# Causal mask of the transposed attention scores: from a TensorE product added in PSUM to a bitwise AND on VectorE

## The chip, the cores and the metric

One Trainium2 chip, one program on all 8 of its cores. Each core computes half of the rows of one of four batch elements: cores 2b and 2b+1 share batch element b, one takes the even rows and one the odd rows (`parity`). No core talks to another. The time of an execution is the device time of its slowest core, in microseconds (us). Before the change: 142.09 us, the median of 3 runs (141.01 to 142.3).

## The reference, cut to what matters

```
x = L0_attention(x, ctx, key mask); layernorm            # 154 keys from ctx
scores = einsum("bqhd,bkhd->bhqk", Q, Kp) / sqrt(8)      # self attention, 16 heads of 8
mask = jnp.tril(jnp.ones((Sq, Sk), bool))
scores = jnp.where(mask, scores, -jnp.inf)
a = jax.nn.softmax(scores, axis=-1)
o = einsum("bhqk,bkhd->bqhd", a, V); @ wo + bo; x = layernorm(x + o)
x = layernorm(x + cross_attention(x, ctx))               # 154 keys from ctx again
x = layernorm(x + moe(x))                                # 8 experts, top 2, gelu, width 512
```

Four batch elements of 512 rows and 128 features, all in float32.

## The kernel before, in words

A core works in six units: units 0 and 1 are layer 0 (the first attention) for 256 rows each, which cover all 512 rows of its batch element, since the self attention needs all keys. Units 2 and 3 are the self attention (layer 1) for the core's own two tiles of 128 rows: unit 2 looks at 256 keys, unit 3 at 512. Units 4 and 5 are the cross attention (layer 2) for the same two tiles, and the experts follow them.

The 16 heads stand in 4 groups of 4. Each head's queries and keys lie in a strip of 32 partitions (`q_stack`, `k_self`), of which a spare row carries minus the maximum of the head's scores. One unit of attention is:

* `a` steps: TensorE makes scores with queries on partitions into one of two banks (`A_BANKS`), VectorE takes the maximum of each row into `neg_max` (`maxima`; in the self attention with a mask added by the same instruction). In the self attention a step is one head strip: 512 columns, as 2 groups of 256 keys in unit 2 and one group of 512 keys in unit 3.
* `max` steps: TensorE transposes `neg_max`, VectorE adds it into `q_stack` (`add_max`).
* `b` steps: TensorE makes the scores a second time, transposed (keys on partitions), with the maximum already taken off, into one of two banks (`B_BANKS`); ScalarE writes their exponential to `probs` (`exp`). Unit 2 has 8 such steps, unit 3 has 16, each 128x512.
* `av` steps: TensorE multiplies `probs` with the values (and a column of ones, which gives the sum). Then `o` (ScalarE copies the bank), `turn`, `turn back`, `y`, `norm`: division by the sum, output product, residual and layer norm.

Before the change the causal mask of the transposed scores is a product: `mask_b` multiplies `ident16` (128x128, bfloat16) with `causal` (128x256, bfloat16, 0 or -1e38) into the b bank with `start=i == 0`, and the score products of `strip_b` are added to it. Only the last 256 columns of a group can hold masked pairs, so that is two products for each b step of unit 2 (two groups) and one for each of unit 3: 2x8 + 16 = 32 products. `ident16` and `causal` are made by two copies on GpSimd at the start, once the `masks` transfer has landed.

The order of all work is written out by hand in lists of tokens, one list for each engine: `ORDER_TEXT` (TensorE), `VECTOR_TEXT`, `SCALAR_TEXT`, `POOL_TEXT`. Each engine goes through its own list strictly in order and waits on semaphores that count the steps of the others. A token such as `b.2.0.1` is kind, unit, group and item. `spin.n.i` stands for n products on a zero tile (`warm`, 128x128, bfloat16) whose result nobody reads. `strips_together` joins neighbouring a and b steps whose strips and banks differ, so that their products run in different strips of the array side by side. `EMPTIED` and `JOB_BANKS` deal two further banks in turn to all other TensorE steps. `PROB_SLOTS` is 3: the first b step of a group waits until the `av` that read its slot three groups earlier is done.

Of the kernel before, what the change touches and what calls it, by code (L numbers as in the profile page):

```python
# [15 lines left out]
BF16 = mybir.dt.bfloat16  # L16
# [106 lines left out]
def kind(step):  # L123
    return step[0]
# [34 lines left out]
b.3.3.0 b.3.3.3 a.4.1.1 a.4.1.0 max.4.2 av.3.2 av.3.3 max.4.1 b.4.0.1 b.4.0.0 turn.3 a.4.3.0 a.4.3.1 b.4.1.0 b.4.2.0
turn_back.3 av.4.0 max.4.3 b.4.1.1 b.4.2.1 y.3 b.4.3.0 b.4.3.1 av.4.1 av.4.2 av.4.3 norm.3 turn.4 proj.q.5 turn_back.4  # L160
spin.12.33 y.4 spin.2.34 spin.2.35 q_stack.5.0 a.5.0.0 norm.4 spin.9.36 a.5.1.1 a.5.3.1 logits.0 h.0.2 spin.4.37
a.5.3.0 a.5.1.0 a.5.0.1 a.5.2.1 h.0.1 h.0.0 out.0.2 h.0.3 max.5.0 a.5.2.0 out.0.1 b.5.0.1 b.5.0.0 max.5.1 max.5.3
out.0.3 share_turn.0 max.5.2 b.5.3.0 b.5.1.0 av.5.0 b2.0 b.5.2.1 b.5.2.0 h.0.5 b.5.1.1 b.5.3.1 out.0.0 h.0.4 av.5.1
av.5.2 av.5.3 h.0.7 turn.5 out.0.5 turn_back.5 h.0.6 y.5 out.0.4 out.0.6 norm.5 out.0.7 logits.1 h.1.1 h.1.2 h.1.3
out.1.1 h.1.5 h.1.0 out.1.2 h.1.4 h.1.6 out.1.3 share_turn.1 out.1.0 b2.1 out.1.5 h.1.7 out.1.4 out.1.6 out.1.7
top_two.0 share.0 acc.0.0 acc.0.1 acc.0.2 acc.0.3 acc.0.4 acc.0.5 acc.0.6 acc.0.7 end.0 top_two.1 share.1 acc.1.0
acc.1.1 acc.1.2 acc.1.3 acc.1.4 acc.1.5 last.0 acc.1.6 acc.1.7 end.1 last.1 o.0 o.1 o.2 o.3 o.4 o.5
# [10 lines left out]
select.k.1 select.k.0 key_mask proj.k.ctx0 select.q.1 proj.q.0 k_stack.ctx0.0 ones.ctx0 k_stack.ctx0.1 a.0.1.2 a.0.1.0  # L178
a.0.1.1 a.0.0.2 proj.q.1 a.0.2.2 a.0.0.1 max.0.1 a.0.0.0 a.0.3.1 a.0.3.2 max.0.0 a.0.2.1 a.0.2.0 proj.k.ctx2 a.1.3.2
a.0.3.0 max.0.2 a.1.1.0 a.1.3.0 ones.ctx2 a.1.0.2 max.0.3 a.1.1.1 a.1.1.2 max.1.1 a.1.0.1 a.1.0.0 a.1.3.1 max.1.0  # L180
a.1.2.2 turn.0 a.1.2.0 max.1.3 a.1.2.1 y.0 max.1.2 norm.0 proj.q.2 proj.k.self0 k_stack.ctx2.0 turn.1 a.2.0.0 a.2.0.3
k_stack.ctx2.1 a.2.0.2 a.2.0.1 ones.self0 y.1 max.2.0 norm.1 a.2.1.1 a.2.1.0 proj.k.self1 proj.q.3 a.2.1.2 a.2.1.3
max.2.1 a.3.0.1 a.3.0.0 a.3.1.1 a.3.0.2 a.3.0.3 a.3.1.0 max.3.0 a.3.1.3 a.3.3.0 a.3.1.2 turn.2 a.3.2.0 max.3.1 a.3.3.3
a.3.2.1 y.2 a.3.2.3 norm.2 a.3.2.2 max.3.2 proj.q.4 a.3.3.1 a.3.3.2 a.4.0.0 max.3.3 a.4.0.1 a.4.2.1 a.4.2.0 max.4.0
a.4.1.1 a.4.1.0 max.4.2 max.4.1 turn.3 a.4.3.0 a.4.3.1 max.4.3 y.3 norm.3 turn.4 proj.q.5 y.4 norm.4 a.5.0.0 a.5.1.1
logits.0 a.5.3.1 a.5.3.0 a.5.1.0 a.5.0.1 top_two.0 share.0 max.5.0 a.5.2.1 a.5.2.0 max.5.1 max.5.3 share_turn.0
max.5.2 b2.0 acc.0.0 acc.0.1 acc.0.2 acc.0.3 turn.5 y.5 norm.5 acc.0.4 logits.1 acc.0.5 acc.0.6 acc.0.7 end.0
# [1147 lines left out]
```

## Time and profile before

| | |
|---|---|
| median of 3 runs | 142.09 us |
| the profiled execution | 141.92 us |
| span of its slowest core (core 6), first to last instruction | 140.1 us |
| spans of the 8 cores | 138.8 to 140.1 us |
| TensorE busy | 129.1 us in 1349 instructions |
| VectorE busy | 82.7 us in 305 |
| ScalarE busy | 82.0 us in 209 |
| GpSimd busy | 28.2 us in 56 |

The difference of 1.8 us between the profiled execution's time and its span lies around the first and last instruction. Busy TensorE includes the time in which a product runs out of the array while the next already streams, so neighbouring products overlap in it; the distance from the start of one to the start of the next is in the chain of waits. Layer 0 fills about 0 to 42 us, units 2 and 3 about 42 to 84 us, units 4 and 5 with the experts the rest.

### The profile page before, as it was taken

The numbers are of one execution on the slowest core, as the hardware profiler recorded it, in microseconds if no ns is written. First come the engines' busy times: TensorE is split into PE (matmuls) and PEld (weight loads), VectorE is DVE, ScalarE is ACT, GpSimd is POOL, SyncE is SP. The second block draws the span as 40 slices with busy tenths as digits, with TensorE's granted clock in tenths as the row PEclk, the third lists the DMA queues.
The fourth block names the chain that finished last, engine by engine and source line by source line (L and its number), as shares of the span: only waits on it lengthen the run. The fifth ranks groups of instructions, "written<-read, shape, count | busy, mean of one in ns | idle before, by whom it ended". The sixth has DMA issues, their size and how long they took to land.

```text
span 140.1 us, 3632 instructions; the slowest of 8 cores (138.8 to 140.1 us)
## 1 busy us (share of the span) xinstructions
PE 129.1 (92%) x1349; PEld 108.3 (77%) x1349; DVE 82.7 (59%) x305; ACT 82.0 (59%) x209; POOL 28.2 (20%) x56
## 2 busy tenths in 40 slices
PE   7899999999998999889999999879999999899970
PEld 7798897676586777657778688667998988899970
DVE  2659996587337987567974545447762413670462
ACT  4458594884865247463577547437586873578130
POOL 8705723002200340000040000124400002630001
PEclk9999999999999999999999999999999999999999
DMA  4289889981000000000000000000000000000000
GB/s 88 50 133 333 194 255 355 299 251 38 5 0 0 0 7 0 0 0 7 0 0 5 0 5 0 5 0 0 0 5 2 0 5 0 0 2 0 5 19 19
DMA packets 4659, 7.30 MB, mean 52 GB/s; under 512 B 665, under 2 KB 2210, under 8 KB 4642
## 3 DMA queue, kind: packets, MB, share of 16 engines
q1 hardware_dynamic: 4496, 7.04, 18.5%
q8 instruction: 11, 0.18, 0.6%
q10 hardware_dynamic: 146, 0.03, 0.1%
q14 instruction: 6, 0.05, 0.1%
HBM read 6.94 MB, written 0.13 MB: 50 GB/s over the span
## 4 chain that ended last, share of the span: by engine, by line
PE 65%; DVE 13%; issue 12%; ACT 4%; DMA 3%; POOL 1%; SPq 1%; POOLq 0%; DVEq 0%
PE bank L1146 12%; PE bank L1043 7%; PE bank L992 6%; PE bank L1129 6%; PE bank L1205 5%; DVE bank L797 4%; PE bank L1223 4%; PE bank L1088 4%; PE bank L1242 4%; DMA second<-in_second 3%; PE bank L978 3%; PE bank L1110 3%; PE bank L1079 2%; PE bank L1058 2%; PE bank L1126 2%
## 5 line engine op out<-in xcount | busy, mean ns | idle before, releaser
L585 ACT ACTIVATE probs<-bank 128x512 f32<-128x512 f32 (+2 forms) x64 | 31.3, 530 | 19.8 <-PE bank L1088 12.3
L792 DVE TENSOR_REDUCE neg_max<-bank 128x2 fp32r<-128x308 f32 (+1 forms) x40 | 20.5, 538 | 7.0 <-PE bank L1043 6.5
L797 DVE CUSTOM_DVE_ANT_0 bank<-bank,masks 128x256 f32<-128x256 f32 (+1 forms) x32 | 17.3, 579 | 3.6 <-PE bank L1079 3.5
L679 POOL TENSOR_TENSOR rstd<-var_eps,minus_half 128x1 f32<-128x1 f32 (+1 forms) x6 | 3.6, 602 | 68.5 <-DVE var_eps L848 68.5
L1205 PE MATMUL bank<-x_t,w 128*128 128x128 f32 x128 | 16.7, 278 | 0.4 <-ACT hidden_own L621 0.4
L1043 PE MATMUL bank<-k_ctx,q_stack 128*128 128x154 f32 (+2 forms) x48 | 14.9, 359 | 1.5 <-ACT q_stack L536 0.8
L1205 PEld LDWEIGHTS bank<-x_t,w 128*128 128x128 f32 x128 | 15.3, 192 | 0.8 <-issue 0.8
L1242 PE MATMUL bank<-warm 128*128 128x128 bf16 x143 | 14.2, 247 | 1.0 <-DVE warm L714 1.0
L1242 PEld LDWEIGHTS bank<-warm 128*128 128x128 bf16 x143 | 10.9, 113 | 2.0 <-DVE warm L714 1.0
L1146 PE MATMUL bank<-probs,v_ctx 128*32 128x256 f32 (+1 forms) x256 | 12.3, 329 | 0.0
L621 ACT ACTIVATE v_self<-bank,cols 128x128 f32<-128x128 f32 x32 | 8.9, 376 | 5.1 <-PE bank L1205 5.1
L621 ACT ACTIVATE hidden_own<-bank,cols 128x128 f32<-128x128 f32 x32 | 9.0, 379 | 4.1 <-PE bank L1205 4.1
L1129 PE MATMUL bank<-q_stack,k_ctx 128*128 128x256 f32 (+1 forms) x64 | 11.1, 287 | 0.1
L1043 PEld LDWEIGHTS bank<-k_ctx,q_stack 128*128 128x128 f32 x48 | 8.1, 188 | 3.6 <-issue 1.1
L807 DVE TENSOR_TENSOR q_stack<-bank,q_stack 128x128 fp32r<-128x128 f32 (+1 forms) x22 | 7.5, 346 | 5.2 <-PE bank L1110 5.2
L1079 PE MATMUL bank<-k_self,q_stack 32*128 32x256 f32 (+1 forms) x32 | 9.4, 406 | 1.3 <-DVE neg_max L797 0.6
L1088 PE MATMUL bank<-q_stack,k_self 32*128 32x128 f32 x96 | 9.9, 283 | 0.0
L1129 PEld LDWEIGHTS bank<-q_stack,k_ctx 128*128 128x128 f32 x64 | 9.1, 190 | 0.7 <-ACT probs L585 0.3
L1088 PEld LDWEIGHTS bank<-q_stack,k_self 32*128 32x128 f32 x96 | 7.8, 185 | 2.0 <-issue 1.8
L1146 PEld LDWEIGHTS bank<-probs,v_ctx 128*32 128x32 f32 x256 | 6.9, 109 | 2.9 <-ACT probs L585 0.3
L1223 PE MATMUL bank<-w,hidden_own 128*128 128x128 f32 x64 | 8.5, 277 | 0.0
L1223 PE MATMUL bank<-w,v_self 128*128 128x128 f32 x64 | 8.3, 278 | 0.1
(146 smaller groups left out, 230.4 us busy)
## 6 DMA issues: line engine op xcount, KB each, us to landing
w<-in_e_w SPq DMA_DIRECT2D x1, 2048.0 KB, 15.0
rows<-in_rows SPq DMA_DIRECT2D x1, 704.0 KB, 11.5
w<-in_w SPq DMA_DIRECT2D x1, 512.0 KB, 6.5
masks<-in_masks SPq DMA_DIRECT2D x1, 384.0 KB, 7.1
x<-in_x SPq DMA_DIRECT2D x1, 256.0 KB, 7.7
second<-in_second SPq DMA_DIRECT2D x1, 192.0 KB, 4.1
third<-in_third SPq DMA_DIRECT2D x1, 192.0 KB, 2.5
first<-in_first SPq DMA_DIRECT2D x1, 144.0 KB, 2.2
```

Source lines behind the costliest of these rows:

```text
L585: act.activation(probs[slot % PROB_SLOTS][:, at:at + wide], bank[B_BANKS[nth_b[step[1:]] % 2]][:, 0:wide], ACT.Exp, scale=SCALE).then_inc( ...
L621: last = act.activation(hidden[e][:, c, :], job(step)[:, c * P:(c + 1) * P], ACT.Gelu, bias=cols[:, 5 * NL + n:5 * NL + n + 1])
L792: dve.tensor_reduce(to, src, AX.X, ALU.max, negate=True).then_inc(done["a_taken"], 1)
L797: last = dve.tensor_tensor_reduce(src[:, i, :], src[:, i, :], masks[:, 4 * P - nk:4 * P], -1.0, 3.0e38, ALU.add, ALU.min, to[:, i:i + 1])
L1043: last = pe.matmul(dst[:, at:at + heads * nk], q_stack[u][:, g, t * P:(t + 1) * P], k_ctx[:, g, j:j + heads, 0:nk], start=at == 0, stop=Tr ...
L1079: last = pe.matmul(bank[A_BANKS[nth_a[step[1:]] % 2]][:, i * nk:(i + 1) * nk], q_stack[u][strip(n), bunch(u) * g + i, :], k_self[strip(n), ...
L1088: last = pe.matmul(bank[B_BANKS[nth_b[step[1:]] % 2]][:, i * P:(i + 1) * P], k_self[strip(n), group, c * P:(c + 1) * P], q_stack[u][strip( ...
L1129: last = pe.matmul(dst[:, i * nq:(i + 1) * nq], k_ctx[:, g, j, 0:P], q_stack[u][:, g, :], start=i == 0, stop=True, skip_group_check=True)
L1146: last = pe.matmul(bank[AV_BANK][strip(j), m * nq:(m + 1) * nq], v_of(u, c)[:, GH * g + j, :], slot[:, at:at + nq], start=g == 0 and c == ...
L1205: last = pe.matmul(dst[:, c * P:(c + 1) * P], w1[:, e, c * P:(c + 1) * P], x_t[NL][:, P * t:P * (t + 1)], start=True, stop=True)
L1223: last = pe.matmul(out_at(t, e), hidden[e][:, c, :], w2[:, FC * e + c, :], start=c == 0, stop=c == FC - 1)
L1242: pe.matmul(bank[SPIN_BANK][:, 0:P], warm[:, :], warm[:, :], start=True, stop=True, skip_group_check=True)
```

## The change

The 32 products are gone, with `ident16`, `causal` and the two GpSimd copies. In their place `hide_later` on VectorE ands the bits of the exponentials in `probs`, in place, with `allowed` (128x256 int32, -1 or 0), one instruction for each b step: 128x512 elements in unit 2 (8 times) and 128x256 in unit 3 (16 times). It waits for the exponential (`p_ready`) and counts `p_masked`; the `av` steps of units 2 and 3 wait for `p_masked` instead of `p_ready`. `allowed` is a transfer of its own (128 KB), and `masks` is smaller by as much. The four lists are written anew: 24 `hide` tokens are in VectorE's, the order of many steps is another, and the `spin` tokens hold 212 products in place of 127 (16 more stand ahead of the list in both).

```diff
+                def hide_later(step):
+                    _, u, g, n = step
+                    wide, groups = head_cols(u), bunch(u)
+                    slot = probs[by_probs.index((u, g)) % PROB_SLOTS]
+                    every = slot[:, n * groups * wide:(n + 1) * groups * wide].rearrange("p (i n) -> p i n", n=wide)[:, :, wide - 2 * P:wide].bitcast(I32)
+                    bits = allowed[:, :].rearrange("p (o n) -> p o n", o=1).to_broadcast([P, groups, 2 * P])
+                    wait(dve, "p_ready", ("b", u, g, n))
+                    if step == FIRST_SELF["hide"]:
+                        dve.wait_ge(allowed_in, 16)
+                    dve.tensor_tensor(every, every, bits, ALU.bitwise_and).then_inc(done["p_masked"], 1)
...
-                def mask_b(step):
-                    if idx >= 2:
-                        pe.wait_ge(done["p_ready"], idx - 1)
-                    for i in range(bunch(u)):
-                        end = (i + 1) * head_cols(u)
-                        pe.matmul(dst[:, end - 2 * P:end], ident16[:, :], causal[:, :], start=i == 0, stop=False,
-                                  skip_group_check=True)
...
+                    if what == "b" and nth_b[step[1:]] >= 2:
+                        pe.wait_ge(done["p_ready"], nth_b[step[1:]] - 1)
...
-                                     q_stack[u][strip(n), group, :], start=False, stop=True, skip_group_check=True)
+                                     q_stack[u][strip(n), group, :], start=i == 0, stop=True, skip_group_check=True)
...
-                    wait(pe, "p_ready", END_B[u, g // bunch(u)])
+                    if dense(u):
+                        wait(pe, "p_masked", END_HIDE[u, g // bunch(u)])
+                    else:
+                        wait(pe, "p_ready", END_B[u, g // bunch(u)])
...
+                sp.dma_start(allowed[:, :], ins["allowed"]).then_inc(allowed_in, 16)
...
-                pool.tensor_copy(causal[:, :], masks[:, 4 * P:]).then_inc(masks_ready, 1)
-                pool.tensor_copy(ident16[:, :], ident[:, :]).then_inc(masks_ready, 1)
```

Two places show what the lists do. The first is VectorE where unit 2 ends its maxima and unit 3 begins them (an `ISA` row of 128x256 or 128x512 is a masked maximum, the one after it reads the result out, `q_stack` is `add_max`). Before:

```order
L797 ISA bank,neg_max<-bank,masks 128x256
L797 ISA neg_max 128x1
L807 TENSOR_TENSOR q_stack<-bank,q_stack 128x256
L797 ISA bank,neg_max<-bank,masks 128x512
L797 ISA neg_max 128x1
```

And the same place now:

```order
L763 SCALAR_TENSOR_TENSOR q_parts<-bank,cols,q_parts 128x128
L813 TENSOR_TENSOR probs<-probs,allowed 128x512
L763 SCALAR_TENSOR_TENSOR k_parts_self<-bank,cols,k_parts_self 128x256
L813 TENSOR_TENSOR probs<-probs,allowed 128x512 x3
L821 TENSOR_TENSOR q_stack<-bank,q_stack 128x256
L799 ISA bank,neg_max<-bank,masks 128x512
L799 ISA neg_max 128x1
```

Four ANDs now stand between the last maxima of unit 2 and its last `add_max`, one of them ahead of the low part of the keys of the second half.

The second place is TensorE where unit 2 ends its b steps and unit 3 begins its maxima (L1058 is the mask product, L1079 and L1088 the score products in strips for a and b, L1242 a spin). Before:

```order
L992 MATMUL bank<-k_parts_self,select_k 128x256 x4
L1058 MATMUL bank<-causal,ident 128x256 x2
L1079 MATMUL bank<-k_self,q_stack 128x512
L1088 MATMUL bank<-q_stack,k_self 128x128 x4
L1242 MATMUL bank<-warm 128x128 x2
L1058 MATMUL bank<-causal,ident 128x256 x4
```

And now (L1082 and L1091 are the same score products, L1245 a spin, L1149 probabilities times values):

```order
L1006 MATMUL bank<-k_parts_self,select_k 128x256 x4
L1082 MATMUL bank<-k_self,q_stack 128x512
L1091 MATMUL bank<-q_stack,k_self 128x128 x8
L1245 MATMUL bank<-warm 128x128 x18
L1082 MATMUL bank<-k_self,q_stack 128x512
L1091 MATMUL bank<-q_stack,k_self 128x128
L1082 MATMUL bank<-k_self,q_stack 128x512
L1091 MATMUL bank<-q_stack,k_self 128x128 x3
L1245 MATMUL bank<-warm 128x128
L1149 MATMUL bank<-probs,v_self 32x128 x8
```

The mask products are out of the row, and 18 spins stand where before there were 2.

## Rows read from the trace of the kernel before

**Rows 1.** The page's first part: busy us, share of the span, instructions.
```profile
span 140.1 us, 3632 instructions; the slowest of 8 cores (138.8 to 140.1 us)
PE 129.1 (92%) x1349; PEld 108.3 (77%) x1349; DVE 82.7 (59%) x305; ACT 82.0 (59%) x209; POOL 28.2 (20%) x56
```

**Rows 2.** Busy us by stretch: length, PE, PEld, DVE, ACT, POOL; core 6.
```profile
42.80:50.00 7.20, 6.76 (x60) 5.45 (x60) 6.89 (x34) 2.13 (x4) 1.30 (x5) 1.00 0.00 0
50.00:57.90 7.90, 6.94 (x61) 5.50 (x58) 4.92 (x22) 4.59 (x10) 1.47 (x3) 1.00 0.01 3
57.90:75.50 17.60, 16.87 (x224) 12.59 (x221) 13.69 (x44) 10.52 (x22) 1.46 (x3) 1.00 0.01 1
75.50:83.60 8.10, 7.82 (x143) 6.23 (x143) 3.40 (x11) 4.09 (x8) 0.00 (x0) 1.00 0.02 4
83.60:90.40 6.80, 6.57 (x96) 5.37 (x96) 3.24 (x12) 4.51 (x12) 0.55 (x1) 1.00 0.01 2
```

**Rows 3.** VectorE's waits, 50 to 83.6 us: total us, times, longest.
```profile
DVE neg_max L792 <- PE bank L1043: 3.6, 3, 1.7
DVE bank L797 <- PE bank L1079: 3.5, 6, 1.0
DVE q_stack L807 <- PE bank L1110: 1.2, 2, 0.7
DVE k_parts_self L761 <- ACT k_parts_self L517: 1.0, 1, 1.0
```

**Rows 4.** Chain that ended last: start us, us, what; whole span and 54 to 92 us.
```profile
55.65 0.32 DVE bank L797
56.09 0.46 PE bank L1110 x2
56.56 0.44 DVE q_stack L807
...
78.04 0.24 PE bank L1058 x2
78.28 0.59 PE bank L1088 x8
...
80.28 0.24 PE bank L1058 x2
...
81.65 1.89 PE bank L1146 x64
...
88.04 1.49 PE bank L1146 x48
89.56 0.38 ACT o_t L591
...
91.56 0.67 PE bank L1242 x12
```

**Rows 5.** Groups by line and form: count, busy us, mean ns, idle before.
```profile
L733 DVE TENSOR_TENSOR select_k<-patterns,cols 128x512 fp32r<-128x512 uint8 x2 | 1.3, 690 | 1.9 <-DMA patterns<-in_patterns 1.9
L807 DVE TENSOR_TENSOR q_stack<-bank,q_stack 128x256 fp32r<-128x256 f32 x10 | 4.2, 419 | 1.7 <-PE bank L1110 1.7
L807 DVE TENSOR_TENSOR q_stack<-bank,q_stack 128x128 fp32r<-128x128 f32 x12 | 3.3, 285 | 3.6 <-PE bank L1110 3.6
L1058 PE MATMUL bank<-causal,ident 128*128 128x256 bf16 x32 | 6.3, 275 | 0.3 <-DVE neg_max L797 0.3
```

**Rows 6.** Timeline around 58 us: start us, us, engine, what, [idle before].
```profile
57.95 0.70 DVE L797 CUSTOM_DVE_ANT_0 bank<-bank,masks 128x512 f32<-128x512 f32 x1 [0.96 <-PE bank L1079]
...
58.56 0.73 DVE L797 CUSTOM_DVE_ANT_0 bank<-bank,masks 128x512 f32<-128x512 f32 x1
58.80 0.11 PEld L1058 LDWEIGHTS bank<-causal,ident 128*128 128x128 bf16 x2 [0.22 <-ACT probs L585]
58.80 0.39 PE L1058 MATMUL bank<-causal,ident 128*128 128x256 bf16 x2
```

**Rows 7.** GpSimd's groups, 50 to 84 us.
```profile
L679 POOL TENSOR_TENSOR rstd<-var_eps,minus_half 128x2 f32<-128x2 f32 (+1 forms) x2 | 1.3, 631 | 20.5 <-DVE var_eps L848 20.5
L687 POOL TENSOR_TENSOR y<-z,rows 128x128 f32<-128x128 f32 x2 | 0.9, 455 | 1.2 <-DVE z L854 1.2
L690 POOL TENSOR_TENSOR x<-y,beta_bo 128x128 f32<-128x128 f32 x2 | 0.9, 455 | 0.2
```

More of the change, by code:

```diff
@@ L159 @@
[L159 to L167, printed above, removed]
+spin.3.1 spin.2.2 spin.1.3 spin.1.4 proj.k.ctx0 spin.3.5 spin.3.6 spin.4.7 proj.q.0 k_stack.ctx0.1 spin.5.8 spin.5.9
@@ new lines @@
+y.5 h.0.7 h.0.6 out.0.4 norm.5 out.0.7 out.0.6 logits.1 h.1.0 h.1.1 h.1.2 out.1.0 h.1.4 h.1.3 out.1.2 h.1.5 out.1.1
+h.1.6 out.1.5 share_turn.1 out.1.3 b2.1 h.1.7 out.1.4 out.1.6 out.1.7 hide.2.0.3 hide.2.0.2 hide.2.0.0 hide.2.0.1
+hide.2.1.2 hide.2.1.1 hide.2.1.0 hide.2.1.3 hide.3.0.1 hide.3.0.3 hide.3.0.0 hide.3.0.2 hide.3.1.3 hide.3.1.0
+hide.3.1.1 hide.3.1.2 hide.3.2.3 hide.3.2.2 hide.3.2.0 hide.3.2.1 hide.3.3.2 hide.3.3.1 hide.3.3.3 hide.3.3.0
+top_two.0 share.0 acc.0.0 acc.0.1 acc.0.2 acc.0.3 acc.0.4 acc.0.5 acc.0.6 acc.0.7 end.0 top_two.1 last.0 share.1
@@ L168 @@
+acc.1.0 acc.1.1 acc.1.2 acc.1.3 acc.1.4 acc.1.5 acc.1.6 acc.1.7 end.1 last.1 o.0 o.1 o.2 o.3 o.4 o.5
 """
@@ L183 @@
[L183 to L187, printed above, removed]
@@ L207 @@
-top_two.1 end.1
+y.0 norm.0 tails.ctx2 y.1 norm.1 y.2 norm.2 y.3 y.4 norm.3 logits.0 top_two.0 norm.4 y.5 logits.1 norm.5 top_two.1
+end.0 end.1
 """
@@ L223 @@
 FIRST_B, END_B = ({s[1:3]: s for s in order if kind(s) == "b"} for order in (ORDER[::-1], ORDER))
-FIRST_SELF = {what: next(s for s in ORDER if kind(s) == what and LAYER[s[1]] == 1) for what in "ab"}
+FIRST_SELF = {what: next(s for s in ORDER if kind(s) == what and LAYER[s[1]] == 1) for what in ("a", "hide")}
+END_HIDE = {s[1:3]: s for s in ORDER if kind(s) == "hide"}
 LAST_OUT = {s[2] // PARK: s for s in ORDER if kind(s) == "out" and s[1] == 0}
@@ L1093, in strips @@
                 def strips(run):
-                    for step in run:
-                        if kind(step) == "b":
-                            mask_b(step)
                     for step in run:
@@ L1284, in causal_masks, with allowed_bits @@
     later = [np.where(keys[None, :] > own[:, None], np.float32(LOW), np.float32(0)) for keys in (own, other)]
-    return np.ascontiguousarray(np.concatenate([np.zeros((P, 2 * P), np.float32)] + later + [m.T for m in later], axis=1))
+    return np.ascontiguousarray(np.concatenate([np.zeros((P, 2 * P), np.float32)] + later, axis=1))
+def allowed_bits(parity):
+    own = 2 * np.arange(P) + parity
+    other = 2 * np.arange(P) + 1 - parity
+    return np.ascontiguousarray(np.concatenate([np.where(keys[:, None] > own[None, :], np.int32(0), np.int32(-1)) for keys in (own, other)], axis=1))
 def kernel(**inputs):
```

102 lines of the change are left out of this document (53 added, 49 removed).

## The prediction

> **What bounds the kernel now.** I read the page's first part to see which engine is full, the busy times by stretch to see where, VectorE's waits to see how much room the moved work finds, and the chain to see what one mask product is worth. The page has TensorE busy for 129.1 of 140.1 us and VectorE for 82.7 [rows 1]. The change touches 42 to 84 us, where units 2 and 3 run. The stretches show two regimes. From 42.8 to 50.0 us VectorE is busy 6.89 of 7.20 us: the masked maxima of unit 2 are the limit, and the chain still runs over them at 55.65 us, then over the transposed maxima at 56.09 and `add_max` at 56.56 [rows 2, 4]. From 57.9 to 83.6 us TensorE is busy 16.87 + 7.82 = 24.69 of 25.70 us, and VectorE 13.69 + 3.40 = 17.09 us [rows 2]. There TensorE sets the pace, and VectorE mostly waits for its banks: 3.5 us in six waits for L1079 and 3.6 us in three for L1043 [rows 3].
>
> **What is removed.** 32 mask products [rows 5]. Their mean of 275 ns is latency; what they hold up is the distance to the next product. On the chain two of them take 0.24 us at 78.04 and at 80.28 us, 0.12 us each [rows 4]. 22 of the 32 lie behind 57.9 us, on the engine that sets the pace: 22 x 0.12 = -2.6 us of TensorE. The first 10 lie where it waits for VectorE anyway: I price them at nothing, and the cover is those maxima; without it they are worth 10 x 0.12 = 1.2 us. Where a full-array mask product stood between two strip runs, TensorE was seen idle 0.22 us before the pair at 58.80, but there it waited for ScalarE [rows 6], so I add nothing for that. The two GpSimd copies end long before anything needs them, the transfers carry the same bytes in one more issue: both at nothing.
>
> **What is added on VectorE.** The trace has no AND, and no VectorE operation on 128x256 with both operands in SBUF. The nearest row for 128x512 from SBUF is `select_k`, 690 ns, the pair of them 1.3 us in all, so 0.65 us each in sequence; for 128x256 it is `add_max` with one operand in PSUM, 419 ns, and 285 ns at 128x128 [rows 5], so 134 ns for 128 more columns. Neighbours overlap by some 60 ns, so I take 0.36 us in sequence. Sum: 8 x 0.65 + 16 x 0.36 = 5.2 + 5.8 = 11.0 us. Upper end, no overlap: 8 x 0.69 + 16 x 0.42 = 12.2 us. Lower end, only the columns at 134 ns for 128: 8 x 0.536 + 16 x 0.268 = 8.6 us. The 11.0 us are less busy time than VectorE has idle, but not by much. Its idle time by stretch is 7.90 - 4.92 = 3.0 us (50.0 to 57.9), 17.60 - 13.69 = 3.9 us (57.9 to 75.5) and 8.10 - 3.40 = 4.7 us (75.5 to 83.6), 11.6 us in all [rows 2].
>
> By the new list four ANDs of unit 2 stand ahead of `add_max` of its second group: 4 x 0.65 = 2.6 us into 3.0 us of idle. The other four of unit 2 and five of unit 3 stand between the first and the last masked maximum of unit 3: 4 x 0.65 + 5 x 0.36 = 4.4 us into 3.9 us, so this stretch grows by 0.5 us on VectorE alone. Eleven stand behind it, among the first maxima of unit 4: 11 x 0.36 = 4.0 us into 4.7 us. From the first maximum of unit 3, at 57.95 us [rows 6], to the last AND VectorE then has 17.1 us of today's work, less about 0.7 us that the list now puts behind the last AND (one maximum and one `add_max` of unit 4), and 4.4 + 4.0 = 8.4 us of ANDs: 24.8 us, so the last AND ends at 82.8 us at the earliest. The last `av` of unit 3 waits for it. Two such steps take 1.89 us today, from 81.65 to 83.54 [rows 4], one takes 0.95, so it ends near 83.7 us, 0.2 us later than now, and that only if VectorE never waits for 25 us. In a list worked off in order that is too good; I add 0.7 us, a tenth of the 3.6 + 3.5 us that it waits for TensorE's banks now [rows 3]: 0.9 us late in all.
>
> **What the new lists do on TensorE.** Spins grow by 85. Twelve spins in sequence take 0.67 us [rows 4], 56 ns each: 85 x 0.056 = 4.8 us. 45 of them stand between the first maximum of unit 3 and the last b step, 63 against 18: +2.5 us against the 2.6 us of mask products. So TensorE's own list is as long there as it was, and it gives no time back unless the spins stand in waits that existed before. 27 further ones stand around unit 2, where VectorE sets the pace: nothing. 10 stand in layer 0 and 3 in the experts, 0.6 us and 0.2 us if not covered; in both places the old trace has TensorE waiting (for the second transfer, for the layer norm), so I take +0.1 us together. One b step and one a step of unit 4, 0.5 us of TensorE work by their L1129 and L1043 neighbours, now come before the last `av` of unit 3 and no longer after it. The work from 83.54 us to the last `av` of unit 4, which ends at 88.04 + 1.49 = 89.53 us [rows 4], gets shorter by this: -0.5 us.
>
> **Sum** against the profiled execution: 141.92 + 0.9 + 0.1 - 0.5 = 142.4 us. The median of the three runs is 142.09 us, 0.2 us above that execution, which I leave out as noise. Forecast 142.4 us, no change that can be told from none; 1% is about what a measurement of this kernel can tell.
>
> **Rivals.**
>
> *VectorE becomes the bound in full.* The waits it meets today stay beside the ANDs: it waits for TensorE in 9 places for 7.1 us [rows 3], each because a bank is filled late, and an AND fills such a gap only if it stands in just that place and its exponential is done. If a third to a half of the 7.1 us stays, 2.4 to 3.6 us in place of my 0.7, the sum is 144.1 to 145.3 us; I take 144.6 us. It passes the 1% from 143.5 - 141.7 = 1.8 us of unfilled waits on. For it: VectorE would have to be busy without a break for 25 us, and the nearest it comes today is 6.89 of 7.20 us [rows 2]. Against it: an AND can be placed late, since only the `av` needs it.
>
> *TensorE stays the bound and its list gets shorter.* The new spins stand only in waits that the old list also had, so the 2.6 us of mask products come back; and the ANDs cost the lower end. VectorE's 24.8 us then shrink by 8.4 x (1 - 8.6/11.0) = 1.8 us, the last `av` ends 1.6 us earlier than now, and with the 0.5 us behind it the sum is 141.92 - 1.6 - 0.5 + 0.1 = 139.9 us. With the ANDs at 11.0 us VectorE lets none of this through. For it: masks are on the chain itself [rows 4], and TensorE's 24.69 of 25.70 us count each product's latency in, so true waits may hide there. Against it: 45 more spins in that very stretch, and the AND's nearest row.
>
> *GpSimd and VectorE get in each other's way.* An AND is the first long VectorE operation of this stage with both inputs in SBUF, and GpSimd's six operations from 50 to 84 us also read SBUF (455 and 631 ns [rows 7]). If each stands behind one AND or holds one up, on the path that is the rstd and the z of two layer norms: 2 x 0.4 us more than the forecast, 143.2 us. The Trainium skill says under "SBUF — State Buffer", section "SBUF: two separate sides", that a VectorE operation with two SBUF inputs and a GpSimd operation that reads SBUF take a shared port as an exclusive lock; no row here shows such a pair.
>
> *The change does not do what it says* can't be: the diff leaves no mask product.
>
> **Chances.** Forecast 0.43 (its own range 141.2 to 143.4 us), VectorE the bound 0.31, TensorE shorter 0.22, GpSimd 0.04. Faster by over 1% (under 140.7 us) is the third case, and a little of the forecast's for layer 0's new order: 0.23. Slower by over 1% (over 143.5 us) is the second: 0.31. Within: 0.46. The range of eight in ten reaches from the third case's value, 140.0, to near the second's upper one, 145.0 us.
>
> **What the profile afterwards would show.** L813 with 128x512 near 0.69 us and 128x256 near 0.4 us: the price. DVE busy in units 2 and 3 up by 10 to 12 us, its idle time in the self stage down from 11.6 us to about 1: right; 3 us and more with a later last `av`: the second case. Last AND and last L1149 of 128x128 on probabilities and v_self near 84.4 us: the forecast; below 82.5 us: the third case. L1245 x228. Waits of POOL rstd or of ANDs for each other over 0.3 us: the fourth. I am wrong in kind if layer 0 or the experts move by more than 0.7 us either way, since I take them as unmoved.

## The result, and the profile after

| | before | after |
|---|---|---|
| median | 141.95 us, 4 runs (141.01 to 142.3) | 146.84 us, 4 runs (146.46 to 147.14) |
| the profiled execution | 141.92 us | 146.46 us |
| spans of the 8 cores in it | 138.8 to 140.1 us | 138.8 to 144.7 us |

The ratio is 1.0352, 95% interval 1.0257 to 1.0448: 3.5% slower, outside the range of the prediction. The place where the time went is in the first view that one opens, the span and the mean granted clock of each core, after:

```profile
core 0: 140.5 us, clock 0.995
...
core 3: 138.8 us, clock 0.994
core 4: 144.7 us, clock 0.959
core 5: 143.1 us, clock 0.957
core 6: 138.9 us, clock 0.993
core 7: 139.0 us, clock 1.000
```

Six cores have about the spans that the cores had before (138.8 to 140.6 us against 138.8 to 140.1), and two are 4 us longer at a mean clock of 0.96. The page is that of core 4. Its first part, the row of granted clocks, the chain and the groups that answer to [rows 1, 4, 5]:

```profile
span 144.7 us, 3767 instructions; the slowest of 8 cores (138.8 to 144.7 us)
PE 134.8 (93%) x1402; PEld 114.0 (79%) x1402; DVE 92.5 (64%) x329; ACT 83.2 (57%) x209; POOL 27.6 (19%) x54
...
PEclk9999999999999999999998557999999999999997
...
PE 71%; issue 10%; DVE 6%; ACT 3%; POOL 3%; DMA 3%; SPq 1%; POOLq 0%; DVEq 0%
...
L1245 PE MATMUL bank<-warm 128*128 128x128 bf16 x228 | 19.8, 238 | 1.0 <-DVE warm L716 1.0
...
L813 DVE TENSOR_TENSOR probs<-probs,allowed 128x256 int32<-128x256 int32 (+1 forms) x24 | 11.5, 508 | 1.0 <-ACT probs L591 0.9
```

TensorE is busy 5.7 us more than before although 32 mask products are gone, and slices 22 to 25 of 40 show a clock of 8, 5, 5 and 7 tenths where before there were only nines. VectorE has its 24 ANDs and 9.8 us more work, but its part of the chain is 6%: it isn't what ends last.

The stretches of core 5 (columns as in [rows 2], the granted clock after POOL's) place the fall:

```profile
60.00:76.00 16.00, 15.61 (x207) 12.32 (x206) 14.55 (x49) 9.14 (x19) 1.58 (x3) 1.00 0.01 3
...
75.00:76.00 1.00, 0.89 (x11) 0.73 (x9) 1.00 (x4) 0.85 (x2) 0.00 (x0) 1.00 0.00 0
76.00:77.00 1.00, 1.00 (x13) 0.63 (x14) 0.50 (x2) 0.87 (x2) 0.00 (x0) 0.60 0.00 0
77.00:80.00 3.00, 3.00 (x41) 2.42 (x34) 1.49 (x5) 0.45 (x2) 0.00 (x0) 0.50 0.03 5
...
83.00:86.00 3.00, 3.00 (x35) 2.48 (x27) 0.85 (x2) 1.17 (x3) 0.00 (x0) 0.50 0.00 0
86.00:87.00 1.00, 1.00 (x30) 0.89 (x32) 0.80 (x3) 0.07 (x1) 0.00 (x0) 0.78 0.00 0
87.00:88.00 1.00, 1.00 (x18) 0.75 (x10) 0.55 (x2) 0.61 (x3) 0.00 (x0) 1.00 0.00 0
```

The clock is 1.00, the 2.4 GHz level, up to about 76 us, then 0.50, the 1.2 GHz level, for some 10 us. Core 4 does the same about 2 us later, which is the same point of its program, since it is already 1.6 us behind at the first maximum of unit 2 (44.13 us against 42.49; core 0, which didn't fall and ends at 140.5 us, has it at 44.02). In the 16 us ahead of the fall TensorE doesn't idle more than elsewhere: it is busy for 15.61 us on core 5, for 15.59 on core 7, which kept its clock in the same program, and for 15.55 on core 3 of the kernel before. What half the clock means for single products is seen by the groups of core 5 between 77 and 86 us, and of core 3, which kept its clock, in the same stretch:

```profile
L1149 PE MATMUL bank<-probs,v_self 128*32 128x128 f32 x64 | 3.9, 421 | 0.0
...
L1091 PE MATMUL bank<-q_stack,k_self 32*128 32x128 f32 x16 | 2.2, 426 | 0.0
```
```profile
L1149 PE MATMUL bank<-probs,v_self 128*32 128x128 f32 x77 | 2.8, 275 | 0.0
...
L1091 PE MATMUL bank<-q_stack,k_self 32*128 32x128 f32 x16 | 1.3, 281 | 0.2 <-issue 0.2
```

A score product takes 426 ns in place of 281, `av` products 421 in place of 275. The chain of core 4 runs through that stretch on TensorE alone, with 1.87 us for 32 `av` products where an undisturbed one takes 1.08 us:

```profile
77.11 0.66 PE bank L1091 x8
77.77 0.49 PE bank L1057 x2
78.26 1.87 PE bank L1149 x32
80.12 1.04 PE bank L1091 x7
```

The price of one fall is the difference between cores of one start: 144.7 - 140.5 = 4.2 us on core 4, 143.1 - 138.9 = 4.2 us on core 5. Over five runs of the changed kernel 19 of 40 core spans carry it (clock 0.957 to 0.960), on other cores each time, between two and five of the eight. The rest are 138.6 to 139.3 us (16) and 140.5 to 140.7 (5). None of the eight cores of the kernel before does in its profile (clock 0.993 and more). With nearly one core in two falling, the slowest of eight has always fallen.

One thing is needed to read the core spans below: in some executions of any kernel, that of before too, two or more cores of one die show a mean clock of about 0.945 or less from another fall, late in the span and to 0.81, not to 0.50 (in the profile of experiment 5 from about 104 us to the end), and those are left out.

### The profile page after: what moved, and what is told of

Its sections match the earlier page's. It is cut to its first block, busy times and chain, and to the rows that moved or that the text cites. A ratio compares the mean times of both kernels' runs of the same rounds, so it can differ in the third digit from the quotient of the medians.

```text
span 144.7 us, 3767 instructions; the slowest of 8 cores (138.8 to 144.7 us)
## 1 busy us (share of the span) xinstructions
PE 134.8 (93%) x1402; PEld 114.0 (79%) x1402; DVE 92.5 (64%) x329; ACT 83.2 (57%) x209; POOL 27.6 (19%) x54
## 4 chain that ended last, share of the span: by engine, by line
PE 71%; issue 10%; DVE 6%; ACT 3%; POOL 3%; DMA 3%; SPq 1%; POOLq 0%; DVEq 0%
PE bank L1149 12%; PE bank L1245 7%; PE bank L1057 7%; PE bank L1006 6%; PE bank L1129 5%; PE bank L1091 5%; PE bank L1208 5%; PE bank L1226 5%; PE bank L1082 4%; PE bank L992 3%; DMA second<-in_second 3%; PE bank L1110 2%; PE bank L1178 2%; PE bank L1040 1%; PE bank L1126 1%
## 5 line engine op out<-in xcount | busy, mean ns | idle before, releaser
L591 ACT ACTIVATE probs<-bank 128x512 f32<-128x512 f32 (+2 forms) x64 | 31.8, 529 | 21.6 <-PE bank L1091 12.3
L1245 PE MATMUL bank<-warm 128*128 128x128 bf16 x228 | 19.8, 238 | 1.0 <-DVE warm L716 1.0
L1245 PEld LDWEIGHTS bank<-warm 128*128 128x128 bf16 x228 | 15.9, 108 | 2.7 <-DVE warm L716 1.0
L1057 PE MATMUL bank<-k_ctx,q_stack 128*128 128x462 f32 (+2 forms) x48 | 15.2, 378 | 0.5 <-DVE neg_max L794 0.4
L1129 PE MATMUL bank<-q_stack,k_ctx 128*128 128x256 f32 (+1 forms) x64 | 12.4, 304 | 0.1
L1149 PE MATMUL bank<-probs,v_ctx 128*32 128x256 f32 (+1 forms) x256 | 12.5, 330 | 0.0
L813 DVE TENSOR_TENSOR probs<-probs,allowed 128x256 int32<-128x256 int32 (+1 forms) x24 | 11.5, 508 | 1.0 <-ACT probs L591 0.9
L1091 PE MATMUL bank<-q_stack,k_self 32*128 32x128 f32 x96 | 10.8, 306 | 0.3
L1057 PEld LDWEIGHTS bank<-k_ctx,q_stack 128*128 128x128 f32 x48 | 8.7, 202 | 2.4 <-DVE neg_max L794 1.3
L1091 PEld LDWEIGHTS bank<-q_stack,k_self 32*128 32x128 f32 x96 | 8.6, 207 | 1.9 <-issue 1.2
L1082 PE MATMUL bank<-k_self,q_stack 32*128 32x256 f32 (+1 forms) x32 | 9.3, 406 | 0.8 <-ACT q_stack L542 0.4
L1149 PEld LDWEIGHTS bank<-probs,v_ctx 128*32 128x32 f32 x256 | 6.8, 109 | 3.0 <-ACT probs L591 0.3
L1149 PE MATMUL bank<-probs,v_self 128*32 128x128 f32 x192 | 8.8, 336 | 0.0
## 6 DMA issues: line engine op xcount, KB each, us to landing
first<-in_first SPq DMA_DIRECT2D x1, 144.0 KB, 2.3
```

The costliest lines, as they stand in the source:

```text
L591: act.activation(probs[slot % PROB_SLOTS][:, at:at + wide], bank[B_BANKS[nth_b[step[1:]] % 2]][:, 0:wide], ACT.Exp, scale=SCALE).then_inc( ...
L813: dve.tensor_tensor(every, every, bits, ALU.bitwise_and).then_inc(done["p_masked"], 1)
L1057: last = pe.matmul(dst[:, at:at + heads * nk], q_stack[u][:, g, t * P:(t + 1) * P], k_ctx[:, g, j:j + heads, 0:nk], start=at == 0, stop=Tr ...
L1082: last = pe.matmul(bank[A_BANKS[nth_a[step[1:]] % 2]][:, i * nk:(i + 1) * nk], q_stack[u][strip(n), bunch(u) * g + i, :], k_self[strip(n), ...
L1091: last = pe.matmul(bank[B_BANKS[nth_b[step[1:]] % 2]][:, i * P:(i + 1) * P], k_self[strip(n), group, c * P:(c + 1) * P], q_stack[u][strip( ...
L1129: last = pe.matmul(dst[:, i * nq:(i + 1) * nq], k_ctx[:, g, j, 0:P], q_stack[u][:, g, :], start=i == 0, stop=True, skip_group_check=True)
```

## The experiments

Theory M: the 32 mask products did a second job. They kept TensorE's granted clock at 2.4 GHz in the stretch of strip products, and the new lists' spins replace that almost, but not on every core. Rival V: VectorE, busy nearly without a break from 50 to 84 us, makes TensorE's steps late, and the clock falls for that, or the time is VectorE's anyway. Rival L: the new lists themselves (the order of steps) are the cause.

**1. More spins in the changed kernel.** Ahead of each b step as many spins as the mask products had columns, 64 in all:

```diff
                     for step in run:
+                        if kind(step) == "b":
+                            spin(("spin", 2 * bunch(step[1])))
+                    for step in run:
                         wait_for_strips(step)
```

> The changed kernel, with spins put back where the mask products stood: ahead of each b step of units 2 and 3 as many full-array columns as before (2x128 for each removed 256), 64 spins in all. Theory M (the clock falls on some cores near 76 us because the full-array mask products are gone from the stretch of strip products): no core below a mean clock of 0.99, time 142 to 143.5 us. Theory L (the new order and the new places of the spins do it): cores at 0.958 stay, 146 to 148 us. Theory A (VectorE's ANDs hold TensorE up and it idles): cores at 0.958 stay too.

143.93 us, ratio to before 1.0178 (1.0094 to 1.0262). All eight cores of the profiled run end at 141.7 to 141.9 us with a clock of 0.992 to 1.000. Three runs took 143.72 to 143.94 us; a fourth took 160.04, with the four cores of one die at clocks of 0.845 to 0.947, and on the same chip a run of the kernel before took 154.13 us, with four cores at 0.871 to 0.981. In the other 28 core spans no clock is below 0.992: the fall of the changed kernel is gone there, with the same ANDs and the same lists. But each core is 3 us longer than an unfallen one without the spins (138.8 us): 64 x 0.056 = 3.6 us were added, and 3.0 us of it arrive at the end. The stretch from 57.9 to 75.5 us, of core 2:

```profile
57.90:75.50 17.60, 17.60 (x261) 14.03 (x258) 14.88 (x47) 9.09 (x19) 1.59 (x3) 1.00 0.01 2
```

TensorE is busy without a gap and VectorE idle for 2.7 us: TensorE sets the pace, with the ANDs in. That speaks against V in both of its forms.

**2. The kernel before with nothing in place of the mask products.** The transposed scores are then not masked.

```diff
-                    for i in range(bunch(u)):
-                        end = (i + 1) * head_cols(u)
-                        pe.matmul(dst[:, end - 2 * P:end], ident16[:, :], causal[:, :], start=i == 0, stop=False,
-                                  skip_group_check=True)
...
-                                     q_stack[u][strip(n), group, :], start=False, stop=True, skip_group_check=True)
+                                     q_stack[u][strip(n), group, :], start=i == 0, stop=True, skip_group_check=True)
```

> The kernel before with its old lists, its 32 mask products left out and nothing in their place (the transposed scores are then not masked, so that part of the computation is missing). M: cores at about 0.96 as in the changed kernel, 144 to 147 us. L and A: all cores at 0.99 to 1.0, and the time tells what the mask products cost: by the forecast 2.6 us of TensorE, 139.3 us; if other waits take their place 141 us.

156.82 us, ratio 1.1114 (1.0993 to 1.1235). Work was only taken away, and the kernel is 11% slower. All eight cores have a mean clock of 0.838 to 0.877. Stretches of core 0:

```profile
50.00:56.00 6.00, 5.32 (x42) 4.43 (x42) 4.43 (x20) 4.27 (x10) 0.96 (x3) 1.00 0.02 4
56.00:58.00 2.00, 1.18 (x15) 1.00 (x15) 0.93 (x2) 0.61 (x2) 0.00 (x0) 0.97 0.00 0
58.00:94.00 36.00, 35.51 (x306) 28.27 (x309) 17.08 (x53) 14.52 (x29) 1.46 (x3) 0.50 0.00 1
```

From 58 to 94 us the clock stays at 0.50 while TensorE is busy 35.5 of 36 us. But ahead of the fall it idles more than before: from 48 to 58 us it is busy 8.01 us on core 0, against 9.03 in the kernel before, and on all eight cores 1.52 of the 2 us from 48 to 50, where the kernel before has 2.00; two cores (1 and 7) fall at 50 us. So the mask products also filled waits, and this experiment alone doesn't tell whether the clock goes for the idling. Neither ANDs nor new lists are in this kernel, so neither V nor L can be the whole of it: taking the mask products away is enough.

**3. The changed kernel without the ANDs.** `hide_later` issues nothing, and the `av` steps of units 2 and 3 wait for `p_ready`, so the transposed scores are not masked:

```diff
-                    wait(dve, "p_ready", ("b", u, g, n))
-                    if step == FIRST_SELF["hide"]:
-                        dve.wait_ge(allowed_in, 16)
-                    dve.tensor_tensor(every, every, bits, ALU.bitwise_and).then_inc(done["p_masked"], 1)
...
-                    if dense(u):
-                        wait(pe, "p_masked", END_HIDE[u, g // bunch(u)])
-                    else:
-                        wait(pe, "p_ready", END_B[u, g // bunch(u)])
+                    wait(pe, "p_ready", END_B[u, g // bunch(u)])
```

> The changed kernel with its lists, but without the 24 ANDs, the av steps wait for the exponentials (the transposed scores are not masked). A: all cores at 0.99 to 1.0, 140 to 142 us. M and L: cores at 0.958 in about half of the places, 145 to 147 us; undisturbed cores tell what the ANDs cost: spans of 138.0 to 138.8 us against 138.7 us with them.

Two kinds of run: 141.48 and 141.57 us, where no core fell, and 144.68 and 145.23 us, where some did (four of the 32 core spans, clock 0.958 or 0.959, 142.3 to 142.6 us). The other spans are 138.1 to 139.1 us, the middle one 138.5, against 139.0 with the ANDs. So 24 ANDs cost about 0.4 us where the clock holds, and the fall happens without them as well. It is rarer here, 4 of 32 in place of 19 of 40, but the two need not be of one chip, so whether the ANDs help it along by making steps late is not shown. They aren't needed for it: V falls, but for such a share.

**4. The changed kernel without the spins of units 2 and 3.** The tokens `spin.26.21` to `spin.10.38` are struck out of `ORDER_TEXT`, nothing else. They hold 126 products: the 72 that the change adds there and the 54 that the kernel before had there already.

> The changed kernel without the 18 spin tokens of units 2 and 3 (126 spins). M: what the mask products gave is now missing in full, the clock falls on all cores for some tens of us as in the kernel before without its mask products (mean clock 0.86, 156.8 us): 152 to 160 us. If the spins are only padding: clock as in the changed kernel, and spans shorter by what they cost, down to 136 us on undisturbed cores.

159.56 us, ratio 1.1311 (1.1271 to 1.1352), clocks 0.814 to 0.839 on all cores. Stretches of core 4:

```profile
42.00:44.00 2.00, 1.50 (x12) 1.16 (x12) 1.97 (x12) 0.59 (x2) 0.00 (x0) 1.00 0.00 0
44.00:46.00 2.00, 1.31 (x6) 1.07 (x7) 1.90 (x7) 0.92 (x2) 0.43 (x2) 0.58 0.00 0
46.00:48.00 2.00, 1.99 (x10) 1.72 (x8) 1.48 (x7) 0.69 (x1) 0.72 (x3) 0.50 0.00 0
```

It falls at 44 us, where TensorE waits for the maxima of unit 2, and is at 1.00 again only after 100 us. These spins, of which I had priced the added ones as 56 ns of dead weight each, are worth 13 us together (159.56 us against 146.84). Here too the fall comes with idling, 1.19 us in the four from 42 to 46.

**5. The kernel before with spins for mask products**, again without a mask. The diff of experiment 2, and in the place of the loop:

```diff
+                    spin(("spin", 2 * bunch(u)))
```

> The kernel before with old lists, its mask products replaced in their places by as many columns of full-array spins into the idle bank (no masks in the transposed scores, which are then not masked). M: the mask products' arithmetic and bank do not matter, so as the kernel before: undisturbed spans 138.7 to 139.5 us, clock 0.99 to 1.0, 141 to 142.5 us. If something else about the mask products matters: 150 us and more, as without them (156.8 us).

The spans that were undisturbed are 138.3 to 139.2 us, a few 139.9 to 140.1, with a clock of 0.994 to 1.000, against 138.4 to 139.2 us of the kernel before in its best run on that chip. One run of six had only such spans and took 141.81 us; three of seven of the kernel before did, at 140.95 to 141.16. So 64 products of zeros do for the clock and for the time what the 32 mask products did. What they compute doesn't matter for it. Between this and experiment 2 (156.82 us) lies the whole second job: some 15 us.

**6. Fewer added spins.** Experiment 1's edit cut down: one spin ahead of each b step of unit 3, 16 in all, and in another kernel only for its first two groups, 8 in all.

```diff
+                        if kind(step) == "b" and step[1] == 3:
+                            spin(("spin", 1))
```

> The changed kernel with one spin more ahead of each b step of unit 3, 16 in all, a quarter of the fillers of the run before (64), which took all cores back to full clock and cost 3.1 us of span. Theory M (full-array work among the strip products is what holds the clock up) with a small shortage: few or no cores at 0.96, undisturbed spans 138.8 + 16 x 0.056 = 139.7 us if TensorE sets the pace, time 142 to 143 us. If the shortage is large: cores at 0.96 as often as in the changed kernel, 146 us and more.

> The changed kernel with 8 spins more, one ahead of each b step of the first two groups of unit 3, which stand before the point near 76 us where the clock fell. 16 of them in all of unit 3 were enough (time 142.5 us, spans 139.4 us). If each spin counts by its place ahead of the fall: few cores at 0.96, undisturbed spans 138.8 + 8 x 0.056 = 139.2 us, 142 us. If the amount counts: cores at 0.96 in a quarter of the places, 145 to 146 us.

With 16: 142.53 us (141.69 to 143.1), ratio 1.0105 (1.0019 to 1.0191), and none of 32 core spans near 0.958; 29 of them are 138.8 to 139.9 us, three 140.7 to 141.3 at a clock of 0.98. With 8: 146.34 us (143.44 to 146.95), and 5 of 32 spans fell (0.953 to 0.959). With none it was 19 of 40. The share falls as spins are added. The time doesn't follow in proportion, as the slowest of eight decides: at 5 of 32, three runs of four still have a fallen core, and only the fourth took 143.44 us. The 8 and the 16 ran on different chips, and the kernel with none need not have run on either, which I can't separate from the dose. The three spans at 0.98 have no trace, so which fall they had is open; core 0 of experiment 8, at 0.99, fell late and to 0.81, from about 129 to 136 us.

**7. Strip products as filler.** Experiment 1 again, but each of the 64 spins uses 32 rows of `warm` only (`warm[strip(0), :]`), the shape of the score products.

> The run with 64 fillers again, but each filler is a product of one strip of 32 partitions (32x128 by 128 columns) in place of the full array; the time that TensorE is kept occupied is the same. If any work in those places would do: all cores at 0.99 to 1.0, spans near 141.8 us. If it was full-array work that counted: cores at 0.96 or less again, 146 us and more.

Two runs, 142.89 and 145.76 us. Thirteen of 16 spans are 139.2 to 140.2 us, one has fallen (144.0 us, 0.958) and two are a little low (141.8 us at 0.992, 141.1 at 0.988). They hold the clock in most places, and cost 0.9 us of span in place of 3.0, as they run beside other strips. So full-array products aren't the only ones that help: 1 of 16 fell, 19 of 40 without any. Whether a full-array product does more for the clock than a strip product can't be read from one fallen core in 16: inconclusive.

**8. The new lists with the mask products, no ANDs.** `mask_b`, `ident16`, `causal` and the two copies are put back into the changed kernel, `hide_later` issues nothing, and the `av` steps wait for `p_ready`.

```diff
                     for step in run:
+                        if kind(step) == "b":
+                            mask_b(step)
+                    for step in run:
                         wait_for_strips(step)
...
-                                     q_stack[u][strip(n), group, :], start=i == 0, stop=True, skip_group_check=True)
+                                     q_stack[u][strip(n), group, :], start=False, stop=True, skip_group_check=True)
```

> The new lists with the old work: mask products back in their places, no ANDs (the reference in full is computed). Theory M: all cores at 0.99 to 1.0. If TensorE sets the pace in units 2 and 3, its list is 32 x 0.12 = 3.8 us longer than the changed kernel's, and undisturbed spans are 138.4 (measured without ANDs) + 2.6 to 3.8 = 141 to 142 us, 143.5 us of time: the 85 new spins are then what replaces the mask products, and costs as much. If the spins stand in waits only: spans 138.5 to 139.5 us.

145.19 us (145.08 to 145.34), ratio 1.0211 (1.0164 to 1.0258), and no fallen core in 40 spans. The four cores of one die end at 141.2 to 142.0 us; the other four at 142.4 to 143.5 us with 0.98 to 0.99, as they do in the kernel with 8 spins on the same chip. So L is out as the cause of the fall: in the same order of steps the clock holds once the products are back. On the same chip 5 of 32 fell in the kernel with 8 spins. What the mask products cost is read against experiment 3, which has the same lists and no ANDs either: the middle span of the undisturbed die is 141.6 us against 138.5, so 3.1 us for 32 products, 0.10 each (on two chips). The prediction had 22 x 0.12 = 2.6 us for those behind 57.9 us and nothing for the first 10; that is some 0.5 us too little in these lists. Against the changed kernel, with its ANDs (139.0 us), it is 2.6 us. TensorE in core 3:

```profile
57.90:75.50 17.60, 17.60 (x245) 13.27 (x244) 11.59 (x37) 8.97 (x19) 1.47 (x3) 1.00 0.01 2
```

**9. The old lists with the ANDs**, each `hide` token in `VECTOR_TEXT` as late as its `av` allows (the first lines of it, against the kernel before); then the same with experiment 1's 64 spins.

```diff
-max.2.1 a.3.0.1 a.3.0.0 a.3.1.1 a.3.0.2 a.3.0.3 a.3.1.0 max.3.0 a.3.1.3 a.3.3.0 a.3.1.2 turn.2 a.3.2.0 max.3.1 a.3.3.3
+hide.2.0.1 hide.2.0.3 max.2.1 a.3.0.1 a.3.0.0 hide.2.0.0 a.3.1.1 a.3.0.2 hide.2.1.2 a.3.0.3 hide.2.1.3 hide.2.0.2
+a.3.1.0 max.3.0 a.3.1.3 hide.2.1.1 hide.2.1.0 a.3.3.0 a.3.1.2 turn.2 hide.3.0.2 hide.3.0.3 a.3.2.0 max.3.1 a.3.3.3
```

> The change with the old lists: ANDs on VectorE in place of the mask products, but TensorE's, ScalarE's and GpSimd's order and all 127 spins as before, the 24 ANDs put into VectorE's old list behind their b step as late as the av steps allow. M: clock near 0.96 on some cores, 145 us and more. L: clock 0.99 to 1.0 on all cores, 141.5 to 144 us, since the av steps stand close behind the ANDs.

> The change with the old lists (166.0 us, mean clock 0.84), and as many full-array columns as before in the mask products' places. M: clock at 0.99 to 1.0 on all cores, and the rest of the loss shows what ANDs cost in a list that was not written for them: TensorE's work is as in the kernel before, so spans of 138.9 us if the ANDs hide in VectorE's 11.6 us of idle time, 141 to 145 us if av steps wait for them. Against M: clock 0.82 to 0.86, 160 us and more.

166.01 us without, ratio 1.1691 (1.1449 to 1.1933), clocks 0.79 to 0.86; and 168.39 us (165.88 and 170.89) with the spins, clocks 0.81 to 0.87. The first has a clock far below the 0.96 that I expected on some cores, and on all of them. What I expected of the second by theory M, a clock near 1 and at most 145 us, missed. Stretches of core 0 of the second, and TensorE's waits there between 56 and 72 us (total us, times, longest):

```profile
50.00:56.00 6.00, 5.51 (x46) 4.59 (x46) 5.00 (x21) 4.53 (x10) 0.91 (x2) 1.00 0.02 4
56.00:58.00 2.00, 1.01 (x13) 0.94 (x13) 1.02 (x3) 0.28 (x1) 0.00 (x0) 0.95 0.00 0
...
62.00:72.00 10.00, 4.72 (x66) 3.34 (x67) 5.83 (x14) 1.08 (x2) 0.00 (x0) 0.50 0.01 2
```
```profile
PE bank L1152 <- DVE probs L813: 5.3, 2, 2.9
PE bank L1082 <- DVE q_stack L821: 1.0, 1, 1.0
```

Here TensorE really idles: busy 1.01 of 2.00 us when the clock goes, then two `av` steps that wait 5.3 us for ANDs. Filler ahead of b steps is no help for a wait ahead of an `av`. So the clock is lost in this stretch in two ways: with idling, as here and in experiments 2 and 4, and without more of it than before, as on core 5 of the changed kernel. The new lists avoid the first. With the old ones and the ANDs in these places the change is 17% slower; other places were not tried.

## Why the prediction was wrong, step by step

**The step that failed** is the first one under what is removed: "22 of the 32 lie behind 57.9 us, on the engine that sets the pace: 22 x 0.12 = -2.6 us of TensorE", and with it the pricing of 85 spins at 56 ns each. Both treat these products as time alone. The sum, the three rivals and the range all take the clock of 1.00 in [rows 2] for granted; not one asks what keeps it there. The missing term is 4.2 us for each core that falls, with nearly one core in two falling, so in all five runs on the slowest of eight: 142.4 + 4.2 = 146.6 us, against 146.84 measured. Experiments 2 and 5 show the term's sign and what carried it before, 1, 4 and 8 that spins or mask products carry it now. The sign was in the code: 127 products on zeros that nobody reads stood in the kernel before, 212 in the new one, and I priced what they cost without asking what they buy.

**The rest of the sum**, read where the clock held. Core 3 is the fair pair, with a span of 138.8 us before and after.

The price of an AND, 0.65 and 0.36 us in sequence, 0.69 and near 0.4 each. Core 3 after, by form:

```profile
L813 DVE TENSOR_TENSOR probs<-probs,allowed 128x256 int32<-128x256 int32 x16 | 6.3, 420 | 0.6 <-ACT probs L591 0.5
L813 DVE TENSOR_TENSOR probs<-probs,allowed 128x512 int32<-128x512 int32 x8 | 5.2, 685 | 0.0
```

685 and 420 ns: right, and the neighbours [rows 5] (690 and 419 ns) were the right ones. Three of 128x512 in sequence take 1.89 us, 0.63 each; two of 128x256 take 0.76 us, 0.38 each.

VectorE's cover. Busy times of core 3, before and then after:

```profile
50.00:57.90 7.90, 7.03 (x58) 5.38 (x56) 5.50 (x23) 5.34 (x12) 0.91 (x2) 1.00 0.01 3
57.90:75.50 17.60, 16.90 (x227) 12.84 (x226) 12.60 (x42) 10.41 (x23) 1.46 (x3) 1.00 0.01 2
75.50:83.60 8.10, 7.82 (x139) 6.49 (x139) 3.81 (x11) 4.28 (x9) 0.00 (x0) 1.00 0.01 2
```
```profile
50.00:57.90 7.90, 7.62 (x78) 6.34 (x78) 7.60 (x24) 4.83 (x10) 0.64 (x2) 1.00 0.01 3
57.90:75.50 17.60, 17.22 (x237) 13.51 (x235) 16.14 (x50) 10.15 (x21) 1.58 (x3) 1.00 0.01 2
75.50:83.60 8.10, 7.90 (x135) 6.15 (x133) 6.76 (x20) 4.35 (x10) 0.00 (x0) 1.00 0.01 2
```

Its idle time goes from 2.4 + 5.0 + 4.3 = 11.7 us to 0.3 + 1.5 + 1.3 = 3.1 us. I had said about 1, so that was off by 2 us. And its waits in that stretch, which answer to [rows 3], shrink to about a quarter, 2.3 us in the three rows against 9.3:

```profile
DVE bank L799 <- PE bank L1082: 1.1, 3, 0.6
DVE q_stack L821 <- PE bank L1110: 0.7, 2, 0.5
DVE probs L813 <- ACT probs L591: 0.5, 1, 0.5
```

The lateness of the last `av` of unit 3, 0.9 us. The last `av` run, on core 3 before and after (start, length):

```profile
80.29 1.95 PE L1146 MATMUL bank<-probs,v_self 128*32 128x128 f32 x64
```
```profile
82.03 1.08 PE L1149 MATMUL bank<-probs,v_self 128*32 128x128 f32 x32
```

It ends at 82.24 us before and 83.11 after: 0.87 us late. The gain of 0.5 us behind it: the last `av` of unit 4 ends at 86.69 + 1.52 = 88.21 us before and at 86.81 + 1.52 = 88.33 after, so 0.1 us of the 0.9 is left, where I expected 0.4. Right in kind, and 0.3 us too high.

TensorE's list as long as before. The spins in 55 to 84 us of core 3, before and after:

```profile
L1242 PE MATMUL bank<-warm 128*128 128x128 bf16 x18 | 1.9, 221 | 0.0
```
```profile
L1245 PE MATMUL bank<-warm 128*128 128x128 bf16 x63 | 5.1, 220 | 0.0
```

18 and 63, as counted from the lists, and experiment 8 gives the other side of the account, 3.1 us for all 32 mask products where the prediction took 2.6 for 22 of them and nothing for 10. Layer 0 and the experts moved by less than the 0.7 us beyond which I would have been wrong in kind: the first maximum of unit 2 starts at 42.21 us after and 42.60 before, and behind the last `av` of unit 4 both have the same time left within 0.1 us. Together, 142.4 us is about the time of this change at full clock, though no run of it had that on every core: the longest span that kept its clock in the profiled execution is 140.6 us, and 1.8 us lie around it, which gives 142.4; the runs of experiment 3 in which no core fell, 141.5 us, with 0.4 for the ANDs give 141.9 (both are estimates). Experiment 6 with 16 spins took 142.53 us.

**The rivals.** *VectorE becomes the bound in full*, 144.6 us with a chance of 0.31, is nearest to the time and still not what happened: its sign of 3 us idle left is there, but the last `av` is 0.87 us late and no more, the ANDs are worth 0.4 us (experiment 3), and of 3.6 us of further products on TensorE 3.0 arrive at the end (experiment 1). Had its time been hit, it would have been for a wrong reason. *TensorE shorter*, 139.9 us, had its mechanism right, in that less TensorE work in that stretch does shorten the span; the lists spend it on spins. *GpSimd and VectorE in each other's way*: GpSimd's `y` of 128x128 takes 457 ns after and 455 before, no sign of it. Its `rstd` of 128x1 does show one, after and in experiment 3, without the ANDs:

```profile
L681 POOL TENSOR_TENSOR rstd<-var_eps,minus_half 128x1 f32<-128x1 f32 x1 | 0.7, 669 | 18.0 <-DVE var_eps L862 18.0
```
```profile
L681 POOL TENSOR_TENSOR rstd<-var_eps,minus_half 128x1 f32<-128x1 f32 x1 | 0.6, 559 | 17.8 <-DVE var_eps L858 17.8
```

On core 3 it starts at 68.69 us, while VectorE runs two ANDs from 68.52 to 69.28 us, and it takes 669 ns; it is 548 ns in the kernel before and 558 in experiment 8, which has the new lists and no ANDs. So the slowing is there, at 0.11 us, below the 0.3 us that the prediction set as its sign.

**What the rows could have told.** The 0.12 us of a mask product was worked out closely, and the clock column of [rows 2], five times 1.00, was not asked about at all. The Trainium skill says under "TensorE: Matmul & The Clock Gate", section "Part 1: The HAM clock gate (the "warmup" mystery)", that the chip's default is the throttled state and that activity releases it. This case's runs agree with it in direction: taking work away costs 11% in experiment 2 and 9% in experiment 4 (159.56 us against 146.84), with a clock of 0.50 for 36 us and for over 50 us on the cores shown. Its section "HAM oscillation — how this bites in real kernels" puts the loss of the clock down to idle gaps between products. Experiments 2, 4 and 9 fit that, and core 5 of the changed kernel doesn't: TensorE is busy 15.61 of 16.00 us ahead of the fall, where the kernel before has 15.55 on core 3, and 0.89 and 1.00 us in the two microseconds at which the clock goes, and the clock goes all the same. By the idle time alone the changed kernel should have kept it. The measurement decides here.

**What stays open.** Why one core falls and its neighbour doesn't in the same program, and in another run the other way round. What it is in a product that holds the clock: in experiments 2, 4 and 9 it may be enough that it fills a wait, on core 5 it isn't, and a busy time that counts each product until its end doesn't tell how full the array is. Whether the shape of the filler matters (experiment 7). And whether there is a list in which the change wins: of all kernels run that mask the scores, the one before stays the fastest, and the best form of the change, with 16 spins more, is 1.0% above it (0.2% to 1.9%). What leaves with the mask products, some 3 us, goes to the spins that stand in for them.

## What to carry to other kernels

Before a product is taken off a nearly full TensorE, ask whether it holds the clock: look at the granted clock through the whole stretch, and try the removal alone, with the freed time filled with products of zeros and unfilled. If filled equals before and unfilled is slower, the product was never free time, and moving its arithmetic to another engine can win only what the filler leaves over. And on eight cores a fall that hits each core one time in eight already sets the time of half the runs or more, so read the clock of every core, not only the page of the slowest or the mean.

## What the runs showed of the hardware

* The granted clock fell to 0.50 after 16 us in which TensorE was busy 98% of the time by the trace (15.61 us), in a stretch with many 32-row strip products. In experiment 2, where it fell after more idling, it stayed there for 36 us while TensorE was busy 35.51 of 36.00 us.
* One fall has an even price, 4.2 us for some 10 us at half clock; were all of that stretch paced by TensorE, it would be 5 us (an estimate from the same two numbers). The other kind of fall, late and to 0.81, is there in kernels with and without the mask products (experiments 5 and 8).
* Products of zeros whose result nobody reads hold the clock as well as those with data (138.3 to 139.2 us against 138.4 to 139.2 us).
* A VectorE AND of int32 from and to SBUF takes 685 ns at 128x512 and 420 ns at 128x256, in place and with a broadcast operand, the same as an addition that writes fp32r at 128x256 from PSUM (419 ns).
* A GpSimd operation of 128x1 took 669 ns while VectorE ran ANDs on two SBUF operands, and 559 ns without them.
* 64 full-array products of 56 ns cost 3.0 us of span in units 2 and 3, and 64 strip products of the same columns 0.9 us.
